# Full-row matmuls ahead of 32-row score units, and two element operations moved to other engines

## The chip, the cores and the metric

The kernel runs on one core of a Trainium2 chip. The metric is device time in microseconds, the median of repeated runs. Before the change it is 265.24 us (three runs, 265.1 to 265.26). The profile comes from one further execution.

## What is computed

Eight batches (B = 8) of 128 x 128 values go through a Sinkhorn balancing, attention with 16 heads of 8 features, a modulated matrix product, and a top-1 mixture-of-experts block with a shared expert. Everything has to be float32-accurate. Cut to its core:

```python
def reference(x, fside_BxS_0, cond_1024, ...):
    plan = sinkhorn(x, fside_BxS_0, cond_1024)        # 31 steps, per batch
    q, k, v = proj(plan, Wq, bq), proj(plan, Wk, bk), proj(plan, Wv, bv)
    scores = einsum('bhqd,bhkd->bhqk', q, k) * scale  # 16 heads, d = 8
    x = x + (softmax(scores) @ v) @ Wo.T + bo
    h = modulated(x, cond_1024, weight)
    return x + h + moe(layernorm(h))                  # routed experts + shared expert
```

The function `modulated` stands for a 128 x 128 product with a weight scaled per batch, and `moe` for routing to one of eight experts plus a shared one, added to its input.

## The kernel before

The program is written by hand, one instruction stream per engine, with semaphores between them; no scheduler reorders it. A loop of 31 Sinkhorn steps runs until about 103.7 us of the profiled execution. Then come the projections, the attention stage, and the expert part.

The attention stage is a software pipeline over steps s = 0 to 31, two steps to a batch b. The engines' loops have the same s, and each takes its part of several batches at once:

- `scores(b, l, u)` (L683): unit u covers four heads of one batch, 32 units in all, two to a step. It is one f32 matmul with 32 rows of the array (rows 32l to 32l+31) and 512 columns, out of `qT` and `k_head`, into one of three PSUM banks. It waits for `max_done` of the unit three before.
- `row_max` (L971, VectorE): the negated maximum of each score row, into `neg_max`.
- `max_transpose(b)` (L713): transposes `neg_max` into bank 7. `max_copy` (L979, VectorE) copies 16 x 128 of it into `max_rows`, and SyncE's queue writes that in four DMAs into `q_pad` (L366), so that the second product subtracts the maximum.
- `shifted_scores` (L695), five steps later (LAG = 5): for two units, eight f32 matmuls with 32 rows and 128 columns out of `k_pad` and `q_pad` (L708), into banks 3 to 5. ScalarE takes the exponential of each bank (L574) into `probsT`.
- `weighted(b)` (L721): sixteen f32 matmuls of 128 rows by 32 columns (L730), which give the weighted values and, in a column of ones, the sums of the exponentials. ScalarE copies them to `o_pad` (L582), and SyncE's queue moves them in eight DMAs into `oT_raw` and `den` (L375).
- `normalized(b)` (L985, VectorE): waits for these DMAs (`o_in`), takes the reciprocal of `den` (L987), and multiplies `oT_raw` by it into `oT_sb` (L991).
- `output(b)` (L735) multiplies by Wo, `residual(b)` (L993, VectorE) adds x, `modulated(b)` (L742) follows, then statistics and normalization.

SyncE's loop over b issues first the four `q_pad` DMAs of batch b-1, then the eight `o_pad` DMAs of batch b-3. GpSimd makes `k_head` (L484) and `v_pad` (L491) for the batches to come in a fixed order. An f32 matmul leaves two records and two weight loads in the trace, one for each half of its passes, so 32 score units are 64 records.

Of the kernel before, what the change touches and what calls it, by code (L numbers as in the profile page):

```python
# [51 lines left out]
def adaln_attn_ffn(nc, x, xT, r, c, wqT, wkT, wvT, woT, bias_cols, bv, bo, modT, router, gate_up, down, zero_row,  # L52
                   token_rows, out):
    with ExitStack() as ctx:
# [339 lines left out]
        def _(pool):  # L394
# [82 lines left out]

            pool.wait_ge(const2_made, 3)
            for b in range(1, B + 2):
# [13 lines left out]

# [23 lines left out]
        def _(act):  # L517
# [65 lines left out]

            def h_copy(b):

                act.wait_ge(h_mm, b + 1)
                if b == 0:
                    act.wait_ge(dnorm_ready, 1)
                nc.scalar.activation(h_sb[:, b, :], bank[6][:, 0:P], ACT.Copy,  # L589
                                     scale=dnorm[:, b:b + 1]).then_inc(h_ready, 1)  # L590

            for s in range(2 * END):
                for unit in t_units(s):
                    probs(*unit)
                b, part = divmod(s, 2)
                if part == 0 and of_batch(b - 7):
                    h_copy(b - 7)
                if part == 1 and of_batch(b - 3):
                    o_copy(b - 3)
                    if b - 3 == B - 1:  # L600
                        root(act, 0)
# [31 lines left out]
        def _(pe):  # L633
# [48 lines left out]

            def scores(b, l, u):  # L683
# [6 lines left out]
                if u >= S_BANKS:  # L690
                    pe.wait_ge(max_done, u - S_BANKS + 1)
                group = slice(ROWS * l, ROWS * l + ROWS)
                mm(bank[u % S_BANKS][:], qT[group, b, :], k_head[group, b % 2], start=True, stop=True).then_inc(s_mm, 1)  # L693

            def shifted_scores(units):  # L695
                for b, i, u in units:
# [6 lines left out]
                    if u >= T_BANKS:  # L703
                        pe.wait_ge(prob_done, u - T_BANKS + 1)
                for l in range(LAYERS):
# [7 lines left out]
            def max_transpose(b):  # L713
                pe.wait_ge(max_done, HG * (b + 1))
                if b == 0:
                    pe.wait_ge(v_made, 1)
                if of_batch(b - 5):
# [159 lines left out]
        def _(dve):  # L877
# [101 lines left out]
            def max_copy(b):  # L979
                dve.wait_ge(rows_mm, b + 1)  # L980
                if b >= 2:
                    dve.wait_ge(max_in[b % 2], 16 * LAYERS * (b // 2))
                v.tensor_copy(max_rows[:, b % 2, :], bank[7][0:H, 0:P]).then_inc(max_rows_made, 1)

            def normalized(b):  # L985
                dve.wait_ge(o_in[b % 2], 16 * 2 * LAYERS * (b // 2 + 1))
                v.reciprocal(den[:, b % 2], den[:, b % 2]).then_inc(den_ready, 1)  # L987
                dve.wait_ge(den_ready, b + 1)
                if b >= 2:
                    dve.wait_ge(y_mm, b - 1)  # L990
                v.tensor_tensor(oT_sb[:, b % 2], oT_raw[:, b % 2], den[:, b % 2], ALU.mult).then_inc(oT_ready, 1)  # L991
# [33 lines left out]
            for s in range(2 * END):  # L1025
# [6 lines left out]
                if part == 0:  # L1032
                    if of_batch(b - 6):
                        residual(b - 6)
                    if of_batch(b - 1):
                        max_copy(b - 1)
                else:
                    if of_batch(b - 4):
                        normalized(b - 4)
# [146 lines left out]
```

## Time and profile before

| what | us |
|---|---|
| median of three runs | 265.24 |
| the profiled execution | 265.84 |
| its span in the profile | 264.1 |
| busy in the span: TensorE / VectorE / ScalarE / GpSimd | 175.1 / 143.9 / 70.3 / 102.6 |
| score units L693, 64 records | 28.6 |
| shifted scores L708, 256 records | 27.7 |
| row maxima L975, 32 | 20.6 |
| weighted sums L730, 256 records | 13.5 |

Busy shares are averages over stages with different limits, so they don't say what bounds the attention stage, from about 112 to 191 us. For that one reads the chain of waits (from the last instruction back to what released it), the busy time and granted TensorE clock by stretch, and the timeline of single steps. A granted clock of 1.00 is 2.4 GHz, 0.50 is 1.2 GHz. SPq is SyncE's DMA queue, PEld the weight load of TensorE.

### The profile page before, as it was taken

The page shows a single profiled execution, that of the slowest core. Times are in us where ns is not written, and L with a number is a line of the kernel's source. Part 1 is how long each engine was busy: PE and PEld are TensorE (multiplying, and loading weights), DVE is VectorE, ACT ScalarE, POOL GpSimd, SP SyncE. Part 2 cuts the span into 40 slices and gives each one's busy share as a digit, 9 for nine tenths or more (in the row PEclk, how much of TensorE's full clock was granted, in tenths as well). Part 3 has the DMA queues.
Part 4 walks back from the last instruction along what each step waited for, and adds up shares of the span by engine and source line. Part 5 has one row for each costly group of instructions (what it writes and reads, how often), then busy time and mean ns, then how long its engine had stood idle before and what let it go on. Part 6 is the DMA issues. An engine that isn't in the chain of part 4 may idle for free.

```text
span 264.1 us, 7329 instructions
## 1 busy us (share of the span) xinstructions
PE 175.1 (66%) x2440; PEld 140.3 (53%) x2440; DVE 143.9 (54%) x522; ACT 70.3 (27%) x213; POOL 102.6 (39%) x253
## 2 busy tenths in 40 slices
PE   0126656666666565989997687959454898996710
PEld 0125555555555555654885566747343457885500
DVE  5676766676667667456455444222565865553200
ACT  3930100101101002400343433533412222663300
POOL 7344334333343346862111100100011047887884
PEclk9999999999999999977577675865555599999985
DMA  7795542000000000032000000000000215334433
GB/s 187 242 358 37 35 36 31 0 0 0 0 0 0 0 0 1 19 88 57 2 15 21 13 21 23 21 16 21 24 5 1 80 20 131 51 41 42 38 31 30
DMA packets 14898, 11.49 MB, mean 43 GB/s; under 512 B 2740, under 2 KB 13876, under 8 KB 14628
## 3 DMA queue, kind: packets, MB, share of 16 engines
q1 hardware_dynamic: 11204, 8.81, 14.5%
q0 software_dynamic: 2640, 1.98, 6.5%
q10 hardware_dynamic: 1040, 0.52, 0.7%
q8 instruction: 8, 0.13, 0.2%
q14 instruction: 6, 0.05, 0.1%
HBM read 7.03 MB, written 3.02 MB: 38 GB/s over the span
## 4 chain that ended last, share of the span: by engine, by line
issue 26%; PE 23%; POOL 22%; SPq 16%; DVE 4%; POOLq 4%; DMA 3%; ACT 1%; DVEq 0%
SPq L375 11%; POOL out_dram L511 8%; PE bank L693 4%; SPq L366 4%; PE bank L770 4%; PE bank L708 3%; POOL u_now L433 3%; POOL u_diff L437 2%; POOL u_diff L435 2%; POOL u_prev L442 2%; POOL block_rows L501 2%; PE bank L730 2%; DMA modT_sb<-modT_dram 2%; PE bank L664 1%; POOLq L431 1%
## 5 line engine op out<-in xcount | busy, mean ns | idle before, releaser
L649 PE MATMUL bank<-inv,kr 128*128 128x1 bf16 (+1 forms) x744 | 24.8, 166 | 22.8 <-DVE inv L931 16.7
L649 PEld LDWEIGHTS bank<-inv,kr 128*128 128x128 bf16 x744 | 22.2, 104 | 25.4 <-DVE inv L931 19.2
L693 PE MATMUL bank<-k_head,qT 32*128 32x512 f32 x64 | 28.6, 868 | 2.3 <-DVE neg_max L975 2.2
L708 PE MATMUL bank<-q_pad,k_pad 32*128 32x128 f32 x256 | 27.7, 378 | 3.5 <-DMA q_pad<-max_rows 3.3
L975 DVE TENSOR_REDUCE neg_max<-bank 128x4 f32<-128x512 f32 x32 | 20.6, 683 | 14.1 <-PE bank L693 14.1
L574 ACT ACTIVATE kcT<-bank 128x512 f32<-128x512 f32 x32 | 17.4, 595 | 39.4 <-PE bank L708 39.4
L708 PEld LDWEIGHTS bank<-q_pad,k_pad 32*128 32x128 f32 x256 | 23.9, 273 | 5.3 <-DMA q_pad<-max_rows 3.7
L545 ACT ACTIVATE moved_each<-bank 128x8 f32<-128x8 f32 x31 | 5.5, 177 | 76.2 <-PE bank L658 76.2
L511 POOL DMA_INDIRECT out_dram<-block_out,scatter_index x15 | 23.6, 1576 | 4.6 <-issue 4.6
L649 PE MATMUL bank<-inv,kcT 128*128 128x1 bf16 (+1 forms) x744 | 24.3, 165 | 0.0
L934 DVE TENSOR_TENSOR inv<-inv 128x8 f32<-128x8 f32 x124 | 21.0, 169 | 4.3
L433 POOL TENSOR_TENSOR u_now<-r_sb,inv 128x8 f32<-128x8 f32 x31 | 7.2, 232 | 41.4 <-DVE inv L931 39.6
L649 PEld LDWEIGHTS bank<-inv,kcT 128*128 128x128 bf16 x744 | 22.5, 104 | 0.5
L926 DVE TENSOR_TENSOR_SCAN sums<-bank,floor 128x32 f32<-128x32 f32 x62 | 13.8, 223 | 15.1 <-PE bank L649 15.1
L501 POOL DMA_INDIRECT block_rows<-token_rows_dram,gather_index x15 | 14.7, 979 | 18.8 <-DVE gather_index L1107 14.6
L987 DVE RECIPROCAL den<-den 128x128 f32<-128x128 f32 x8 | 7.6, 953 | 25.9 <-DMA den<-o_pad 25.9
L491 POOL COPY v_pad<-v_sb 128x128 f32<-128x128 f32 x8 | 3.3, 414 | 39.9 <-PE bank L730 38.6
L658 PE MATMUL bank<-moved,ones_bf 128*128 128x8 bf16 x31 | 5.9, 189 | 16.3 <-POOL moved L441 16.3
L931 DVE RECIPROCAL inv<-sums 128x8 f32<-128x8 f32 x62 | 12.6, 203 | 2.1
L730 PE MATMUL bank<-kcT,v_pad 128*32 128x128 f32 x256 | 13.5, 378 | 0.4 <-ACT h_sb L589 0.4
L658 PEld LDWEIGHTS bank<-moved,ones_bf 128*128 128x128 bf16 x31 | 3.3, 105 | 18.9 <-POOL moved L441 18.9
L693 PEld LDWEIGHTS bank<-k_head,qT 32*128 32x128 f32 x64 | 7.9, 240 | 8.7 <-DVE neg_max L975 5.1
(190 smaller groups left out, 333.0 us busy)
## 6 DMA issues: line engine op xcount, KB each, us to landing
gu_sb<-gate_up_dram SPq DMA_DIRECT2D x1, 2304.0 KB, 10.3
down_sb<-down_dram SPq DMA_DIRECT2D x1, 1152.0 KB, 12.6
out_dram<-zero_row_dram SPq DMA_DIRECT2D x1, 960.0 KB, 36.0
token_rows_dram<-rows SPq DMA_DIRECT2D x2, 258.0 KB, 3.9
xT_sb<-xT_dram ACTq DMA_DIRECT2D x1, 512.0 KB, 5.1
x_sb<-x_dram SPq DMA_DIRECT2D x2, 256.0 KB, 4.6
q_pad<-qT SPq DMA_DIRECT2D x8, 64.0 KB, 2.1
k_pad<-kT SPq DMA_DIRECT2D x8, 64.0 KB, 2.1
```

What stands on the lines that cost most here:

```text
L375: sp.dma_start(t[ROWS * l:ROWS * l + ROWS, m % 2, :], o_pad[row:P:STEP, m % 2, l, :]).then_inc(o_in[m % 2], 16)
L433: g.tensor_tensor(u_now[:], r_sb[:], inv[:, 1, 0, :], ALU.mult).then_inc(u_taken, 1)
L501: g.indirect_dma_start(out=block_rows[:, j, :], out_offset=None, in_=token_rows, in_offset=bass.IndirectOffsetOnAxis(gather_index[:, j:j + ...
L511: g.indirect_dma_start(out=out, out_offset=bass.IndirectOffsetOnAxis(scatter_index[:, j:j + 1], 0), in_=block_out[:, j, :], in_offset=None ...
L574: nc.scalar.activation(probsT[:, u % RING], bank[T_BANK + u % T_BANKS][:].rearrange("p (l q) -> p l q", l=LAYERS), ACT.Exp).then_inc(prob_ ...
L649: last = mm(out[:, COLS * b:COLS * b + PARTS - k], upper(matrix[:, k, b, :]), upper(inv[:, side, 0:PARTS - k, b:b + 1]).rearrange("p k b - ...
L693: mm(bank[u % S_BANKS][:], qT[group, b, :], k_head[group, b % 2], start=True, stop=True).then_inc(s_mm, 1)
L708: last = mm(bank[T_BANK + u % T_BANKS][:, P * l:P * l + P], k_pad[rows_i, l, b, :], q_pad[rows_i, l, b, :], start=True, stop=True)
L730: last = mm(bank[6][ROWS * i:ROWS * i + ROWS, P * l:P * l + P], v_pad[:, b % 2, HG * l + i].rearrange("p d s -> p (d s)"), probsT[:, (HG * ...
L926: v.tensor_tensor_scan(sums[:, side].rearrange("p b k -> p (b k)"), bank[2 * side][:, 0:COLS * B], floor[:].rearrange("p b k -> p (b k)"), ...
L934: v.tensor_tensor(inv[:, side, k, :], inv[:, side, k - 1, :], upper(inv[:, side, k - 1, :]), ALU.subtract).then_inc(ready, 1)
L975: v.tensor_reduce(neg_max[:, b % 2, HG * l:HG * l + HG], bank[u % S_BANKS][:].rearrange("p (i k) -> p i k", i=HG), AX.X, ALU.max, negate=T ...
```

## The change

Three things change.

1. `filler(out)` is a bf16 matmul on all 128 rows: weights `ones_bf` (128 x 128), moving operand the upper halves of `kr` for four batches (512 columns), written into the bank that the next real matmul overwrites. One stands in `scores` ahead of each of the 32 units, behind the unit's waits. In `shifted_scores` one stands ahead for each unit of batches 6 and 7 (`b >= B - LAG // 2`), eight in all, two ahead of each group of eight L708 matmuls.
2. `normalized` is split. The reciprocal stays on VectorE (`denominators`). The product goes to GpSimd, at the end of its loop body, whose range is extended so that batches 4 to 7 get theirs.
3. `max_copy` goes from VectorE to ScalarE, at even steps behind the exponentials. `max_transpose(b)` now waits for the copy of batch b-1.

```diff
--- before.py
+++ after.py
@@ -475,8 +475,15 @@
             g.affine_select(out=before[:], in_=before[:], compare_op=ALU.is_ge, fill=0.0, base=-1,
                             pattern=[[1, E], [-1, E]], channel_multiplier=0).then_inc(dispatch_made, 1)
 
+            def normalized(b):
+
+                pool.wait_ge(den_ready, b + 1)
+                if b >= 2:
+                    pool.wait_ge(y_mm, b - 1)
+                g.tensor_tensor(oT_sb[:, b % 2], oT_raw[:, b % 2], den[:, b % 2], ALU.mult).then_inc(oT_ready, 1)
+
             pool.wait_ge(const2_made, 3)
-            for b in range(1, B + 2):
+            for b in range(1, B + 5):
                 if of_batch(b):
                     pool.wait_ge(k_made, b // HB + 1)
                     if b >= 2:
@@ -490,7 +497,9 @@
                         pool.wait_ge(o_mm, m - 1)
                     g.tensor_copy(v_pad[:, m % 2, :, :, 0], v_sb[:, m, :].rearrange("p (h d) -> p h d", h=H)
                                   ).then_inc(v_padded, 1)
-
+                m = b - 5
+                if of_batch(m):
+                    normalized(m)
             pool.wait_ge(h_ready, B)
             g.tensor_tensor(y_sb[:], x2[:], h_sb[:], ALU.add).then_inc(rest_ready, 1)
 
@@ -581,6 +590,13 @@
                     act.wait_ge(o_in[b % 2], 16 * 2 * LAYERS * (b // 2))
                 nc.scalar.copy(o_pad[:, b % 2], bank[6][:].rearrange("p (l q) -> p l q", l=LAYERS)).then_inc(o_copied, 1)
 
+            def max_copy(b):
+
+                act.wait_ge(rows_mm, b + 1)
+                if b >= 2:
+                    act.wait_ge(max_in[b % 2], 16 * LAYERS * (b // 2))
+                nc.scalar.copy(max_rows[:, b % 2, :], bank[7][0:H, 0:P]).then_inc(max_rows_made, 1)
+
             def h_copy(b):
 
                 act.wait_ge(h_mm, b + 1)
@@ -593,6 +609,8 @@
                 for unit in t_units(s):
                     probs(*unit)
                 b, part = divmod(s, 2)
+                if part == 0 and of_batch(b - 1):
+                    max_copy(b - 1)
                 if part == 0 and of_batch(b - 7):
                     h_copy(b - 7)
                 if part == 1 and of_batch(b - 3):
@@ -680,6 +698,10 @@
                                   start=True, stop=True)
                     last.then_inc(proj_mm, 1)
 
+            def filler(out):
+
+                mm(out, ones_bf[:], upper(kr[:, 0, 0:HB, :]), start=True, stop=True)
+
             def scores(b, l, u):
                 if l == 0:
                     if b:
@@ -689,6 +711,7 @@
                     pe.wait_ge(q_made, b // HB + 1)
                 if u >= S_BANKS:
                     pe.wait_ge(max_done, u - S_BANKS + 1)
+                filler(bank[u % S_BANKS][:])
                 group = slice(ROWS * l, ROWS * l + ROWS)
                 mm(bank[u % S_BANKS][:], qT[group, b, :], k_head[group, b % 2], start=True, stop=True).then_inc(s_mm, 1)
 
@@ -702,6 +725,8 @@
                         pe.wait_ge(q_made, 2)
                     if u >= T_BANKS:
                         pe.wait_ge(prob_done, u - T_BANKS + 1)
+                    if b >= B - LAG // 2:
+                        filler(bank[T_BANK + u % T_BANKS][:])
                 for l in range(LAYERS):
                     for b, i, u in units:
                         rows_i = slice(ROWS * i, ROWS * i + ROWS)
@@ -714,6 +739,8 @@
                 pe.wait_ge(max_done, HG * (b + 1))
                 if b == 0:
                     pe.wait_ge(v_made, 1)
+                else:
+                    pe.wait_ge(max_rows_made, b)
                 if of_batch(b - 5):
                     pe.wait_ge(x2_ready, b - 4)
                 nc.tensor.transpose(bank[7][:, 0:P], neg_max[:, b % 2, :], ident[:]).then_inc(rows_mm, 1)
@@ -976,19 +1003,9 @@
                                 bank[u % S_BANKS][:].rearrange("p (i k) -> p i k", i=HG), AX.X, ALU.max,
                                 negate=True).then_inc(max_done, 1)
 
-            def max_copy(b):
-                dve.wait_ge(rows_mm, b + 1)
-                if b >= 2:
-                    dve.wait_ge(max_in[b % 2], 16 * LAYERS * (b // 2))
-                v.tensor_copy(max_rows[:, b % 2, :], bank[7][0:H, 0:P]).then_inc(max_rows_made, 1)
-
-            def normalized(b):
+            def denominators(b):
                 dve.wait_ge(o_in[b % 2], 16 * 2 * LAYERS * (b // 2 + 1))
                 v.reciprocal(den[:, b % 2], den[:, b % 2]).then_inc(den_ready, 1)
-                dve.wait_ge(den_ready, b + 1)
-                if b >= 2:
-                    dve.wait_ge(y_mm, b - 1)
-                v.tensor_tensor(oT_sb[:, b % 2], oT_raw[:, b % 2], den[:, b % 2], ALU.mult).then_inc(oT_ready, 1)
 
             def residual(b):
                 dve.wait_ge(y_mm, b + 1)
@@ -1032,11 +1049,9 @@
                 if part == 0:
                     if of_batch(b - 6):
                         residual(b - 6)
-                    if of_batch(b - 1):
-                        max_copy(b - 1)
                 else:
                     if of_batch(b - 4):
-                        normalized(b - 4)
+                        denominators(b - 4)
                     if of_batch(b - 7):
                         statistics(b - 7)
                 if s == 2 * (B + 3) - 1:
```

The order on TensorE at the start of the attention stage, units 0 to 3 and the value projection (L679). Before:

```order
L693 MATMUL bank0<-k_head,qT 128x512 [waits q_made,k_first]
L693 MATMUL bank1<-k_head,qT 128x512
L693 MATMUL bank2<-k_head,qT 128x512
L693 MATMUL bank0<-k_head,qT 128x512 [waits max_done]
L679 MATMUL bank7<-wvT_sb,planT 128x128 x4
L679 MATMUL bank6<-wvT_sb,planT 128x128 [waits k_made]
L679 MATMUL bank6<-wvT_sb,planT 128x128 x3
```

Now (L703 is the filler, L716 the score unit, L697 the value projection):

```order
L703 MATMUL bank0<-kr,ones_bf 128x512 [waits q_made,k_first]
L716 MATMUL bank0<-k_head,qT 128x512
L703 MATMUL bank1<-kr,ones_bf 128x512
L716 MATMUL bank1<-k_head,qT 128x512
L703 MATMUL bank2<-kr,ones_bf 128x512
L716 MATMUL bank2<-k_head,qT 128x512
L703 MATMUL bank0<-kr,ones_bf 128x512 [waits max_done]
L716 MATMUL bank0<-k_head,qT 128x512
L697 MATMUL bank7<-wvT_sb,planT 128x128 x4
L697 MATMUL bank6<-wvT_sb,planT 128x128 [waits k_made]
L697 MATMUL bank6<-wvT_sb,planT 128x128 x3
```

Between any two score units there is now a matmul on all rows, and the first three units, which stood side by side, are parted.

The order on GpSimd where batches 5 to 7 get their masked keys (`k_head`). Before:

```order
L484 TENSOR_TENSOR k_head<-kT,quad 128x512 [waits s_mm,k_made]
L491 COPY v_pad<-v_sb 128x128 [waits o_mm,v_made]
L484 TENSOR_TENSOR k_head<-kT,quad 128x512 [waits s_mm,k_made]
L491 COPY v_pad<-v_sb 128x128 [waits o_mm,v_made]
L484 TENSOR_TENSOR k_head<-kT,quad 128x512 [waits s_mm,k_made]
L491 COPY v_pad<-v_sb 128x128 [waits o_mm,v_made] x3
```

Now:

```order
L491 TENSOR_TENSOR k_head<-kT,quad 128x512 [waits s_mm,k_made]
L498 COPY v_pad<-v_sb 128x128 [waits o_mm,v_made]
L483 TENSOR_TENSOR oT_sb<-oT_raw,den 128x128 [waits den_ready]
L491 TENSOR_TENSOR k_head<-kT,quad 128x512 [waits s_mm,k_made]
L498 COPY v_pad<-v_sb 128x128 [waits o_mm,v_made]
L483 TENSOR_TENSOR oT_sb<-oT_raw,den 128x128 [waits den_ready]
L491 TENSOR_TENSOR k_head<-kT,quad 128x512 [waits s_mm,k_made]
L498 COPY v_pad<-v_sb 128x128 [waits o_mm,v_made]
L483 TENSOR_TENSOR oT_sb<-oT_raw,den 128x128 [waits y_mm,den_ready]
L498 COPY v_pad<-v_sb 128x128 [waits o_mm,v_made]
```

The product into `oT_sb` now stands behind each `v_pad` and ahead of the next `k_head`, and waits for the reciprocal.

## Rows read from the trace of the kernel before

**Rows 1.** Windows: three stretches; columns as in the first line
```profile
core 0: us, PE busy (x) PEld busy (x) DVE busy (x) ACT busy (x) POOL busy (x), PEclk, DMA share, GB/s
111.90:134.20 22.30, 21.50 (x135) 14.52 (x135) 12.25 (x21) 3.94 (x7) 6.99 (x20) 0.65 0.18 47
134.20:165.40 31.20, 24.99 (x302) 19.83 (x302) 15.28 (x29) 11.38 (x21) 4.37 (x7) 0.72 0.07 19
165.40:190.90 25.50, 18.56 (x203) 15.27 (x199) 8.41 (x27) 10.65 (x21) 0.83 (x2) 0.63 0.07 21
```

**Rows 2.** Chain of waits, 134 to 186 us: start, length, what
```profile
134.22 0.59 ACT o_pad L582
134.83 0.52 SPq L375
...
139.85 0.54 SPq L366
...
173.60 1.53 DMA q_pad<-max_rows
...
185.36 0.59 ACT o_pad L582
185.97 0.47 SPq L375
```

**Rows 3.** Timeline, SyncE's queue in the tail: start, length, what
```profile
178.56 0.59 SPq L375 DMA_DIRECT2D den<-o_pad  x1
...
180.52 0.47 SPq L375 DMA_DIRECT2D oT_raw<-o_pad  x1
...
184.85 0.59 SPq L375 DMA_DIRECT2D den<-o_pad  x1
```

**Rows 4.** Windows between changes of the granted clock (PEclk)
```profile
115.24:118.65 3.41, 3.41 (x18) 3.19 (x18) 1.37 (x3) 0.00 (x0) 1.37 (x2) 0.50 0.38 96
118.65:122.07 3.42, 3.42 (x12) 1.40 (x11) 2.92 (x6) 0.00 (x0) 0.45 (x1) 1.00 0.40 105
122.07:135.72 13.65, 13.65 (x115) 10.49 (x114) 5.83 (x11) 3.84 (x7) 3.30 (x5) 0.50 0.02 6
135.72:142.55 6.83, 5.82 (x84) 3.90 (x78) 4.16 (x8) 3.83 (x7) 1.32 (x2) 1.00 0.07 20
...
173.27:210.80 37.53, 24.36 (x160) 18.40 (x161) 19.81 (x70) 10.02 (x18) 2.34 (x1) 0.50 0.09 25
```

**Rows 5.** Timeline, TensorE where shapes change; PEld is the weight load
```profile
109.55 0.19 PEld L671 LDWEIGHTS bank<-planT,wqT_sb 128*128 128x128 f32 x1 [0.24 <-ACT planT L554]
...
111.93 1.13 PE L693 MATMUL bank<-k_head,qT 32*128 32x512 f32 x6
...
113.83 1.12 PE L693 MATMUL bank<-k_head,qT 32*128 32x512 f32 x2 [0.77 <-DVE neg_max L975]
...
114.88 3.20 PEld L679 LDWEIGHTS bank<-wvT_sb,planT 128*128 128x128 f32 x16 [0.76 <-issue]
114.88 3.49 PE L679 MATMUL bank<-wvT_sb,planT 128*128 128x128 f32 x16
```

**Rows 6.** Timeline, TensorE's steps, at half clock, the last at full
```profile
129.37 0.47 PE L719 MATMUL bank<-ident,neg_max 128*128 128x128 f32 x1
...
129.78 1.22 PE L693 MATMUL bank<-k_head,qT 32*128 32x512 f32 x2
...
132.22 1.94 PE L730 MATMUL bank<-kcT,v_pad 128*32 128x128 f32 x32
...
138.04 1.08 PE L730 MATMUL bank<-kcT,v_pad 128*32 128x128 f32 x32
```

**Rows 7.** Timeline, bf16 matmuls of 56 to 8 columns at half clock
```profile
205.56 0.39 PE L802 MATMUL bank<-one_hot,ones_bf 128*128 128x56 bf16 x7
```

**Rows 8.** Groups by line: count, busy us, mean ns, idle before
```profile
L991 DVE TENSOR_TENSOR oT_sb<-oT_raw,den 128x128 f32<-128x128 f32 x7 | 2.0, 292 | 0.2
L589 ACT ACTIVATE h_sb<-bank,dnorm 128x128 f32<-128x128 f32 x5 | 1.8, 366 | 1.8 <-PE bank L749 1.8
...
L453 POOL TENSOR_TENSOR x_sb<-x_sb,bo_row 128x128 f32<-128x128 f32 x8 | 3.7, 458 | 0.6
```

## The prediction

> **What bounds the kernel now.** I read the chain of waits first, then the granted clock by stretch, then single steps in the timeline. The reader should see three parts in the attention stage. From 111.9 to 134.2 us TensorE is the bound: it is busy 21.5 of 22.3 us [rows 1], and the chain runs through it until ScalarE's first copy of weighted sums at 134.22 [rows 2]. From 134.83 the chain lies on SyncE's queue: each batch issues eight copies out of o_pad (0.59 us each, about 0.64 apart) and four into q_pad (0.54), some 7.4 us a batch, and between 134.83 and 173.6 us it hardly pauses (60 issues; the first of each kind and the transfer that ends the series stand in [rows 2]). TensorE is busy 25 of 31.2 us there [rows 1], so it has about 6 us to spare over four batches. In the tail it matters again: the shifted scores of batch 7 wait for a transfer until 175.13, and the last o_pad group starts only at 185.97, after the copy at 185.36 [rows 2]. SyncE stands idle there for 1.37 us ahead of 180.52 and 0.53 us ahead of 185.97 [rows 3], 1.9 us together. Everything later follows this stage and should move with it.
>
> **The clock.** Rows of stretches [rows 4]: TensorE is busy all of 13.65 us from 122.07 on and has half its clock (1.2 GHz), though score units and the 32-row products of L708 fill it. Ahead of that it had the full clock (2.4 GHz) for 3.4 us with score units alone, and lost it. It had gained it after the value products of L679 (all 128 rows), and gains it again at 135.72 after the first weighted sums (L730, all 128 rows). So 32-row work, however dense, doesn't keep it, and full-row work brings it back. The fillers are full-row work, which speaks for the change. The Trainium skill (page "TensorE: Matmul & The Clock Gate", section "What's actually happening") says that the clock gate follows how busy TensorE has been; by it alone the busy stretch would have been at full clock, and the changed kernel, which is busier, would be at full clock throughout (rival B, 272.6). The row of 13.65 us disagrees.
>
> **What a filler costs.** It isn't shown in the trace. Seven bf16 matmuls with 224 columns in all take from 205.56 to about 205.8 at half clock [rows 7], about 1.1 ns a column with their small fixed costs; 512 columns are then 0.45 to 0.57 us at half, 0.22 to 0.28 at full. I take 0.45 and 0.22. Forty of them (32 in scores, 8 in the shifted scores of batches 6 and 7) are 9 to 18 us of matmul.
>
> **What it takes away** is larger. Now neighbouring units run beside one another, because they lie on different rows: the first three units (six records) together take 1.13 us, and one unit alone takes 1.12 [rows 5]. At half clock two units and eight products of L708 go in 2.44 us, from 129.78 to 132.22 [rows 6]. A matmul on all 128 rows between two units parts them. At half clock the 32-row unit alone is 1.7 us (two records of 0.85, twice the full-clock 0.43), so a unit with its filler is at least 0.85 + 0.22 = 1.07 us at full and 1.7 + 0.45 = 2.15 at half.
>
> **The change of shape costs too.** The single unit starts at 113.83 and the value products at 114.88 [rows 5]: 1.05 us for 0.85 us of streaming, so 0.2 us is lost where 32 rows follow or precede 128. The weight loads show why: within 128x128 work they run ahead (0.19 us each, 0.43 apart, at 109.55), ahead of L679 the loader is idle 0.76 us and starts with the matmul [rows 5]. Each unit now has two such changes. I take 0.35 us a unit at full, 0.45 at half; bounds are 0 and 0.6. A unit is then 1.4 us at full and 2.6 at half. The Trainium skill (same page, "Step-by-step: what each phase is for") says that TensorE pulls weight loads ahead where rows don't conflict or the background buffer takes them; if that held across shapes the unit would be 1.07 us (rival D). The load ahead of L679 disagrees.
>
> **Front, units 0 to 15 until the first weighted sums (now 22.2 us).** All at half: 16 x 2.6 + 3.7 for the values (3.49 in [rows 5] and an edge) + 3 x 0.6 for the transpose of L719 (0.47 in [rows 6] and its edges) + 3 x 0.4 where L708 outlasts the unit beside it (an estimate: a pair with L708 takes 2.44 us now, its units 1.7 and an edge) + 2.3 weighted sums = 50.6 us. All at full: 16 x 1.4 + 1.9 + 1.2 + 0.6 + 1.3 = 27.4 us. By [rows 4] score units lost the clock even while they overlapped, and a filler is a short piece of full-row work beside L679 or L730. So I take full clock for the first 3.3 us and, after the value products have brought it back, for 6.8 us, as long as the stretch from 135.72 on. A microsecond at full does 50.6 / 27.4 = 1.85 us of the half-clock sum; 10.1 us do 18.7, 31.9 remain, 42 in all, against 22.2: **+19.8 us**.
>
> **Middle, four batches until the fifth weighted sums (now 31.2 us).** A batch is, at full, four units (5.6), L708's tails 0.4, a transpose 0.5, L749 and L740 0.8 (each is one product like L679's eight, 0.44 us at half and 0.22 at full, with an edge), weighted sums 1.3 (1.08 in [rows 6]): 8.6 us. At half it is 10.4 + 0.8 + 0.6 + 1.3 + 2.2, some 15. SyncE's 7.4 us are then hidden and TensorE is the bound. Every batch now holds L730, L708, and four fillers; it has more full-row work than a batch of before, and L730 brought the clock back at 135.72 [rows 4]. I take full clock from the first weighted sums on, with 0.8 us of stray waits: 4 x 8.6 + 0.8 = 35.2, **+4.0 us**. At half all through it would be +29.
>
> **Tail (now 25.5 us).** There are no score units; two fillers stand ahead of each pair of L708 units. At full clock L708, L740 and L730 take about half their time of now (L730 1.08 us instead of 1.94, [rows 6]), SyncE's idle stretches vanish in the best case (-1.9 us), and the fillers cost 8 x 0.4 us, most of it behind waits for transfers. I take **-1.0**; bounds -1.9 and, at half clock, where the fillers cost 8 x 0.9, some +5.
>
> **The two moves.** VectorE loses its copy of maxima (L983) and its product (L991, 0.29 us) in each batch [rows 8]. ScalarE gets a 16x128 copy; its 128x128 copy is 0.37 us [rows 8], so up to 0.4, and its queue is mostly waiting. It stands behind the exponentials of the same step, which TensorE has issued before the transpose anyway. GpSimd's 128x128 product is 0.46 us [rows 8] against 0.29, with a hop between engines. Behind the waiting product stand k_head, of two batches on, and v_pad; both are asked for a step or more later, which covers a wait of some us for the copies of den. At the end of the stage, where nothing else is queued, one product of 0.29 us leaves VectorE's row and one of 0.46 stands beside it. I take 0 for both moves; bounds -0.5 and +1.
>
> **The sum.** 19.8 + 4.0 - 1.0 = +22.8 us on the profiled execution's 265.84 (span 264.1). That run is 0.6 us over the median of the three runs, 265.24, so against the median: **288.0 us**.
>
> **Rivals.**
> A (forecast): the front is mostly at half clock, the rest at full. 280 to 297; chance 0.43.
> B: the fillers hold the full clock everywhere, but units are serial with lost load time: +5.2 + 3.2 - 1.0 = +7.4, so 272.6 (268 to 279). For it: full-row work brought the clock back at 118.65 and 135.72 [rows 4]. Against it: score units alone lost it at 122.07, and the filler is the smaller part of each unit. Chance 0.22.
> C: TensorE doesn't get the clock back in the middle either: +19.8 + 29 + 5 would be 319; with one to three of four batches at half, 298 to 315. For it: from 173.27 us on the clock of before stays at half [rows 4] although L730 runs twice. Chance 0.15.
> D, on the other side: the fillers hold the clock and their weight loads are hidden. The unit is 1.07 us, the front 27.4 - 16 x 0.33 = 22.1 us, which is level with now; SyncE stays the bound in the middle; the tail gives 1.3 to 1.9. That is 263.5 (262.5 to 264.6). It decides for faster once a unit with filler costs under about 1.07 us; a cover that the trace doesn't show at any change of shape. Chance 0.15.
> E: the clock is held and the gains are used up by 0.05 us a unit, or the fillers change nothing: 264.7 to 265.8. Chance 0.05.
>
> **How the numbers follow.** Faster is D, same is E (within 0.2%, about what a measurement of this kernel can tell from no change), slower is A, B and C. A, B, D and E hold 0.85; the range from 262.5 to 300 takes them in and leaves out C's upper part and the edges, about 0.18.
>
> **What would show it.** Right: the L703 row near 0.2 us beside it a score row of two records in sequence, no pair of score units starting together; first copy of o_pad near 154 instead of 134.2; granted clock near 0.5 from about 129 on and near 1 once weighted sums run; SyncE no longer on the chain in the middle. Wrong: the clock at 1.0 from 112 to 134 with the first copy near 140 (B) or 134 (D); score units that start beside their neighbour's filler; a pause of TensorE behind ScalarE's copy or GpSimd's product, which would make the moves the cost instead.

## The result and the profile after

The change makes the kernel slower: 292.1 us median of four runs (288.3 to 295.3) against 265.2 us before, a ratio of 1.090 with a 95% interval of 1.082 to 1.097. The ratio rests on the two shorter times, 288.31 and 290.16 us; the two longer ones, 294.06 and 295.26 us, had a lower mean granted clock (0.832 and 0.840 against 0.851 and 0.853). The forecast was 288.0 us in a range of 262.5 to 300. The profiled execution is one of the longer of the four, 294.06 us (span 292.3), so its stages add up to more than the median's difference. The four times lie 7 us apart, those of before 1.1 us (3.9 us in 23 more runs).

I measure the stage by ScalarE's copies into o_pad, which end each batch's weighted sums. **Front** is the first TensorE instruction of the stage until the first copy, **middle** until the fifth, **tail** until the eighth, **rest** until the end of the span.

| us | start | front | middle | tail | rest |
|---|---|---|---|---|---|
| before | 111.93 | 22.3 | 31.3 | 19.9 | 78.7 |
| after | 112.29 | 38.6 | 39.2 | 21.9 | 80.3 |
| difference | +0.4 | +16.3 | +7.9 | +2.0 | +1.6 |

The sum is +28.2 us, as the spans have it. These are the copies of the changed kernel that part the stage and its batches (the first, second, third, fifth and eighth; before, the first was at 134.22 and the eighth at 185.36 [rows 2]):

```profile
150.90 0.59 ACT L591 COPY o_pad<-bank 128x512 f32<-128x512 f32 x1 [0.68 <-PE bank L757]
...
163.24 0.59 ACT L591 COPY o_pad<-bank 128x512 f32<-128x512 f32 x1 [0.68 <-PE bank L757]
...
170.60 0.59 ACT L591 COPY o_pad<-bank 128x512 f32<-128x512 f32 x1 [0.28 <-PE bank L757]
...
190.12 0.59 ACT L591 COPY o_pad<-bank 128x512 f32<-128x512 f32 x1 [1.41 <-PE bank L757]
...
211.98 0.59 ACT L591 COPY o_pad<-bank 128x512 f32<-128x512 f32 x1 [1.28 <-PE bank L757]
```

And these are the windows of the three stages after, which answer to [rows 1]:

```profile
core 0: us, PE busy (x) PEld busy (x) DVE busy (x) ACT busy (x) POOL busy (x), PEclk, DMA share, GB/s
112.30:150.90 38.60, 38.60 (x148) 16.66 (x148) 12.45 (x18) 4.58 (x11) 7.01 (x20) 0.63 0.10 27
150.90:190.10 39.20, 37.15 (x318) 20.66 (x317) 15.18 (x24) 12.15 (x25) 5.64 (x10) 0.76 0.06 15
190.10:212.00 21.90, 20.95 (x197) 14.77 (x197) 2.58 (x6) 8.11 (x18) 1.92 (x5) 0.59 0.06 16
```

The first number is the stretch, the second TensorE's busy time. In the front it is busy without a gap, 38.60 of 38.60 us, at nearly the clock of before (0.63, before 0.65). So the front is longer because there is more to do on TensorE in a row, not because it waits. In the middle it is busy 37.15 of 39.20 us, where it was busy 25 of 31.2.

The chain of work that ended last and the groups of the profile's page say who pays. Before, TensorE (PE) had 23% of that chain and SyncE's queue (SPq) 16%. Now (a line of the chain's shares, then groups with count, busy us, mean ns and idle time; L716 is the score unit, L703 the filler, L1002 the row maxima):

```profile
PE 44%; issue 22%; POOL 17%; SPq 4%; DMA 3%; POOLq 3%; DVE 3%; ACT 1%; DVEq 0%
...
L716 PE MATMUL bank<-k_head,qT 32*128 32x512 f32 x64 | 49.9, 869 | 0.0
L1002 DVE TENSOR_REDUCE neg_max<-bank 128x4 f32<-128x512 f32 x32 | 22.1, 690 | 45.9 <-PE bank L716 45.9
...
L703 PE MATMUL bank<-kr,ones_bf 128*128 128x512 bf16 x40 | 19.6, 509 | 0.0
...
L703 PEld LDWEIGHTS bank<-kr,ones_bf 128*128 128x128 bf16 x40 | 4.4, 114 | 22.4 <-issue 19.7
```

The same 64 score records cover 49.9 us where they covered 28.6, though one lasts as long as before (869 against 868 ns). They no longer lie on top of each other. The filler's loader stands idle 19.7 us "on issue" over 40 loads, about half a microsecond each: its weights weren't loaded beside the 32-row work ahead of them. The timeline shows one unit at full and at half clock:

```profile
112.29 0.40 PE L703 MATMUL bank<-kr,ones_bf 128*128 128x512 bf16 x1
112.61 1.12 PE L716 MATMUL bank<-k_head,qT 32*128 32x512 f32 x2
113.67 0.40 PE L703 MATMUL bank<-kr,ones_bf 128*128 128x512 bf16 x1
...
138.42 0.61 PE L703 MATMUL bank<-kr,ones_bf 128*128 128x512 bf16 x1
138.95 2.07 PE L716 MATMUL bank<-k_head,qT 32*128 32x512 f32 x2
140.96 0.61 PE L703 MATMUL bank<-kr,ones_bf 128*128 128x512 bf16 x1
```

A unit starts every 1.38 us at full clock (112.29 to 113.67) and every 2.54 us at half (138.42 to 140.96). Before, three units went in 1.13 us [rows 5].

The clock by stretch, cut where it changes, answers to [rows 4]:

```profile
109.03:115.86 6.83, 6.80 (x16) 2.30 (x15) 2.93 (x4) 2.75 (x6) 5.86 (x21) 0.99 0.24 62
115.86:122.69 6.83, 6.83 (x20) 3.64 (x19) 2.07 (x3) 0.00 (x0) 1.21 (x2) 0.51 0.36 95
122.69:129.51 6.82, 6.82 (x20) 2.10 (x18) 3.46 (x5) 0.26 (x1) 0.98 (x2) 0.99 0.00 1
129.51:163.65 34.14, 34.14 (x184) 16.32 (x182) 9.16 (x13) 6.92 (x15) 3.32 (x7) 0.50 0.02 5
163.65:184.13 20.48, 18.43 (x186) 10.22 (x185) 8.97 (x14) 7.78 (x17) 4.02 (x8) 1.00 0.07 20
184.13:208.02 23.89, 23.89 (x199) 16.33 (x198) 5.16 (x11) 7.69 (x16) 1.92 (x5) 0.50 0.05 14
```

For 34.14 us TensorE has no gap and half its clock (1.2 GHz). It gets the full clock back only at 163.65, after the second weighted sums:

```profile
149.98 0.85 PE bank L757 x16
150.83 0.54 PE bank L703
151.37 2.00 PE bank L716 x2
...
161.31 1.86 PE bank L757 x32
163.18 0.48 PE bank L703
163.66 1.05 PE bank L716 x2
```

L757 is the weighted sums. The chain now runs through TensorE here, with hardly anything else on it. SyncE's issues, which filled it from 134.83 on before [rows 2], are off it until 208.18.

### The profile page after: what moved, and what is told of

It reads as the page before. It is cut to its first block, busy times and chain, and to the rows that moved or that the text cites. A ratio compares the mean times of both kernels' runs of the same rounds, so it can differ in the third digit from the quotient of the medians.

```text
span 292.3 us, 7411 instructions
## 1 busy us (share of the span) xinstructions
PE 208.8 (71%) x2480; PEld 144.5 (49%) x2480; DVE 141.2 (48%) x506; ACT 71.8 (25%) x221; POOL 106.3 (36%) x261
## 4 chain that ended last, share of the span: by engine, by line
PE 44%; issue 22%; POOL 17%; SPq 4%; DMA 3%; POOLq 3%; DVE 3%; ACT 1%; DVEq 0%
PE bank L716 13%; PE bank L733 6%; PE bank L703 5%; POOL out_dram L520 5%; PE bank L757 4%; SPq L375 3%; PE bank L797 3%; POOL u_now L433 2%; POOL u_diff L437 2%; POOL u_diff L435 2%; POOL u_prev L442 2%; POOL block_rows L510 2%; DMA modT_sb<-modT_dram 2%; PE bank L767 1%; PE bank L682 1%
## 5 line engine op out<-in xcount | busy, mean ns | idle before, releaser
L716 PE MATMUL bank<-k_head,qT 32*128 32x512 f32 x64 | 49.9, 869 | 0.0
L1002 DVE TENSOR_REDUCE neg_max<-bank 128x4 f32<-128x512 f32 x32 | 22.1, 690 | 45.9 <-PE bank L716 45.9
L703 PE MATMUL bank<-kr,ones_bf 128*128 128x512 bf16 x40 | 19.6, 509 | 0.0
L716 PEld LDWEIGHTS bank<-k_head,qT 32*128 32x128 f32 x64 | 12.0, 233 | 11.3 <-issue 11.3
L703 PEld LDWEIGHTS bank<-kr,ones_bf 128*128 128x128 bf16 x40 | 4.4, 114 | 22.4 <-issue 19.7
L491 POOL TENSOR_TENSOR k_head<-kT,quad 128x512 f32<-128x512 f32 x7 | 7.3, 1040 | 18.6 <-PE bank L716 18.6
## 6 DMA issues: line engine op xcount, KB each, us to landing
gu_sb<-gate_up_dram SPq DMA_DIRECT2D x1, 2304.0 KB, 10.4
```

The lines of the kernel that those rows point to most:

```text
L703: mm(out, ones_bf[:], upper(kr[:, 0, 0:HB, :]), start=True, stop=True)
L1002: v.tensor_reduce(neg_max[:, b % 2, HG * l:HG * l + HG], bank[u % S_BANKS][:].rearrange("p (i k) -> p i k", i=HG), AX.X, ALU.max, negate=T ...
```

## The experiments

Stage times are measured as above, on each kernel's profiled execution. "Clock" is the mean granted clock of the front and of the middle.

| kernel | median us | ratio to before (95%) | front | middle | tail | clock |
|---|---|---|---|---|---|---|
| before | 265.0 to 265.2 | 1 | 22.3 | 31.3 | 19.9 | 0.65, 0.72 |
| changed | 292.1 | 1.090 (1.082 to 1.097) | 38.6 | 39.2 | 21.9 | 0.63, 0.76 |
| e1 moves only | 265.0 | 0.999 (0.996 to 1.002) | 21.9 | 30.5 | 20.6 | 0.77, 0.78 |
| e2 fillers only | 289.9 | 1.098 (1.091 to 1.104) | 35.9 | 39.1 | 20.2 | 0.68, 0.77 |
| e3 tail fillers only | 265.5 | 0.999 (0.996 to 1.003) | 21.8 | 30.7 | 20.6 | 0.77, 0.78 |
| e4 8 columns | 294.0 | 1.106 (1.101 to 1.112) | 37.1 | 43.4 | 19.1 | 0.56, 0.58 |
| e5 own rows | 264.5 | 0.998 (0.995 to 1.001) | 20.4 | 28.5 | 21.9 | 0.86, 0.86 |
| e6 paired | 262.9 | 0.993 (0.991 to 0.995) | 19.8 | 29.1 | 20.3 | 1.00, 0.94 |
| e7 two fillers each | 280.8 | (four times, 277.4 to 284.3) | 29.4 | 34.4 | 19.8 | 1.00, 1.00 |
| e8 sums by ScalarE's queue | 269.1 | 1.014 (1.009 to 1.019) | 22.4 | 33.3 | 23.0 | 0.65, 0.62 |
| e9 paired, 8 columns | 266.7 | 1.006 (1.002 to 1.010) | 23.8 | 28.5 | 21.0 | 0.65, 0.87 |
| e10 one filler a pair | 262.6 | 0.992 (0.988 to 0.996) | 21.0 | 29.9 | 20.3 | 0.84, 0.83 |
| e11 changed, paired | 262.5 | 0.989 (0.985 to 0.994) | 19.8 | 29.1 | 19.7 | 1.00, 0.94 |
| e12 e11, sums by GpSimd's queue | 251.4 | 0.950 (0.947 to 0.953) | 19.8 | 23.6 | 16.3 | 1.00, 1.00 |

### Which part of the change costs

**e1**: the changed kernel without fillers.

```diff
-                filler(bank[u % S_BANKS][:])
...
-                    if b >= B - LAG // 2:
-                        filler(bank[T_BANK + u % T_BANKS][:])
```

> The changed kernel without its 40 fillers; the product on GpSimd and the copy of maxima on ScalarE stay. Theory (fillers are the whole cost, as the prediction has it): 264.7 to 266.2 us, against 265.2 of before, SyncE's queue still on the chain in the middle, front 22.2 us. Rival (the new waits carry part of the +24 us: GpSimd's product delays k_head, or the transpose waits for ScalarE's copy): 268 us or more, with TensorE or GpSimd waiting on one another on the chain.

Measured 265.0 us, no change. The two moves together cost and gain nothing that 12 runs can tell.

**e2**: the kernel before with all 40 fillers and neither move.

```diff
+                filler(bank[u % S_BANKS][:])
...
+                    if b >= B - LAG // 2:
+                        filler(bank[T_BANK + u % T_BANKS][:])
```

> The kernel of before with the 40 fillers and nothing else. Theory: within the scatter of the changed kernel, 287 to 296 us. Rival (fillers and moves cost by working together, since the moves add waits on engines that the slower TensorE already delays): 270 to 283 us.

Measured 289.9 us. Its interval overlaps that of the changed kernel, and e1 shows no cost of the moves, so the fillers are the whole cost.

**e3**: the kernel before with only the eight fillers of the tail.

```diff
+                    if b >= B - LAG // 2:
+                        filler(bank[T_BANK + u % T_BANKS][:])
```

> The kernel of before with only the eight fillers ahead of the shifted scores of batches 6 and 7. Theory: this work stands partly behind waits for transfers and the clock may come back earlier, so 263.5 to 266 us. If in the changed kernel's tail the fillers are what made it 3.1 us longer, this run shows it: 268 to 270 us. If the tail there is only longer for its half clock, this run is within 1 us of before.

Measured 265.5 us, no change. The clock of its tail was 0.83 (before 0.67), and the tail isn't shorter: 20.6 us against 19.9. What ends last there isn't TensorE: SyncE's issues are 63% of the chain between 165 and 192 us. The cost is all in the 32 fillers among the score units.

### Parting or streaming

**e4**: the kernel before with 32 fillers of 8 instead of 512 columns, in the scores alone. The diff is against the filler of e2.

```diff
-                mm(out, ones_bf[:], upper(kr[:, 0, 0:HB, :]), start=True, stop=True)
+                mm(out[:, 0:8], ones_bf[:], upper(kr[:, 0, 0, 0:8]), start=True, stop=True)
```

> The kernel of before with a filler of 8 instead of 512 columns ahead of each of the 32 score units (none in the tail). It keeps what parts neighbouring units and the two changes of shape, and takes nearly all of the filler's own streaming away. Theory (parting and change of shape are most of the cost, 1.2 of 1.4 us a unit at full clock and 2.15 of 2.6 at half): 278 to 290 us. Rival (the streaming of the fillers is the cost): 266 to 272 us.

Measured 294.0 us, above even the theory's range: the fillers without their columns cost 4 us more than with them. The timeline of its first units:

```profile
112.69 1.12 PE L698 MATMUL bank<-k_head,qT 32*128 32x512 f32 x2
113.75 0.18 PE L685 MATMUL bank<-kr,ones_bf 128*128 128x8 bf16 x1
113.86 1.12 PE L698 MATMUL bank<-k_head,qT 32*128 32x512 f32 x2
114.91 0.18 PE L685 MATMUL bank<-kr,ones_bf 128*128 128x8 bf16 x1
```

A unit takes 1.16 us at full clock (113.75 to 114.91) with hardly any filler in it. The other 0.22 us of the changed kernel's 1.38 is the filler's streaming. At half clock the same spacing is 2.12 us (121.41 to 123.53). The windows of front and middle:

```profile
112.60:149.70 37.10, 37.10 (x150) 17.90 (x149) 13.00 (x21) 3.99 (x8) 6.17 (x14) 0.56 0.11 28
149.70:193.00 43.30, 41.25 (x318) 25.73 (x317) 17.39 (x32) 11.34 (x21) 4.35 (x7) 0.58 0.05 14
```

TensorE is busy throughout and the clock is lower than with the full fillers (0.56 and 0.58 against 0.63 and 0.76). So the columns are not the cost. They pay part of it back through the clock. What costs is that a matmul on all rows stands between two units.

**e5**: the kernel before with 32 fillers of 512 columns, each on its unit's own 32 rows.

```diff
+                filler(bank[u % S_BANKS][:], group)
...
+                mm(out, ones_bf[group, :], upper(kr[group, 0, 0:HB, :]), start=True, stop=True)
```

> The kernel of before with a filler of 512 columns ahead of each score unit, but on the unit's own 32 rows instead of all 128. It streams as much as the changed kernel's 32 fillers and parts no neighbours, since the rows next to it stay free. Theory (the cost is that units no longer run beside one another): 265 to 271 us, pairs of units still starting together. Rival (what costs is the filler's columns and its own weight load, whatever rows it has): 278 us or more.

Measured 264.5 us, no change from before and a little under the theory's range. Three fillers and three units start together:

```profile
112.84 0.41 PE L685 MATMUL bank<-kr,ones_bf 32*128 32x512 bf16 x3
113.08 1.04 PE L698 MATMUL bank<-k_head,qT 32*128 32x512 f32 x6
```

With rows left free to the neighbour, 32 extra streams of 512 columns are hidden. These fillers are bf16 and load weights of their own, so neither the change of type nor one more load is by itself what cost. The front had the clock at 0.86, but that is one trace, and the same program in front gave 0.65 before and 0.77 in e3. Over the whole span the ten runs had 0.867 on average and the 23 of before 0.861, so it isn't shown that extra columns on 32 rows help the clock.

### Keeping the pair together

**e6**: the kernel before with 32 fillers of 512 columns, both fillers of a step ahead of its two units, for which the waits of both units come first.

```diff
-                for unit in s_units(s):
-                    scores(*unit)
+                units = s_units(s)
+                for sb_, l_, u_ in units:
+                    scores_wait(sb_, l_, u_)
+                    filler(bank[u_ % S_BANKS][:])
+                for unit in units:
+                    scores(*unit)
```

> The kernel of before with the same 32 full-row fillers of 512 columns, but both of a step stand ahead of its two score units, so that the two units follow each other directly. The filler work is that of the changed kernel and only half of the partings is left. Theory: a pair takes about 2.07 + 0.9 us at half clock instead of 5.1, so 270 to 280 us. Rival (a change of shape costs, pairing gives nothing back): 287 us or more.

Measured 262.9 us: 0.7% faster than before, and better than the theory's range, which had assumed half clock. Here are its first steps and the window of its front:

```profile
112.67 0.62 PE L685 MATMUL bank<-kr,ones_bf 128*128 128x512 bf16 x2
113.22 1.13 PE L699 MATMUL bank<-k_head,qT 32*128 32x512 f32 x4
114.28 0.40 PE L685 MATMUL bank<-kr,ones_bf 128*128 128x512 bf16 x1
```

```profile
112.70:132.40 19.70, 17.57 (x149) 8.77 (x149) 11.99 (x21) 3.79 (x7) 6.19 (x14) 1.00 0.20 53
```

Two units (four records) take 1.13 us together, and the step with its fillers 1.61 us (112.67 to 114.28), where the changed kernel needs 2 x 1.38. The clock is full until 151.15 us. Units and fillers are those of e2 (without its eight of the tail, which cost nothing); their order and the wait ahead of the pair are all that differs, and it is worth 27 us, the clock that came with it included.

**e7**: the kernel before with two fillers ahead of each unit, parting as in the changed kernel.

```diff
+                filler(bank[u % S_BANKS][:])
+                filler(bank[u % S_BANKS][:])
```

> The kernel of before with two full-row fillers ahead of each score unit, none in the tail. Asks if more full-row work holds the full clock in the front and the middle. Theory of the prediction (full-row share decides, and one filler is too little): with two the clock is full for more of the front and the middle, 280 to 290 us although each unit is 0.22 us longer at full clock. Rival (the clock stays at half for as long as now, and a unit is 3.0 us there): 296 to 306 us.

Measured 280.8 us, as the theory of the prediction has it. Twice the fillers cost 9 us less than one each. In the profiled execution (277.4 us, the shortest of the four) the clock is full through front and middle:

```profile
112.60:142.10 29.50, 29.50 (x165) 11.77 (x165) 13.04 (x22) 3.90 (x9) 6.22 (x15) 1.00 0.14 36
142.10:176.50 34.40, 32.35 (x334) 17.03 (x334) 18.28 (x29) 11.31 (x23) 4.49 (x7) 1.00 0.06 17
```

It also prices rival B, which had +5.2 and +3.2 us. Without its second filler (0.22 us a unit) the front at full clock would be 29.4 - 16 x 0.22 = 25.9 us, 3.6 more than before, and the middle 34.4 - 3.5 = 30.9, level with before. That is an estimate from one execution. By it the change would have cost some 3 us instead of 27 if the clock had been held, and the rest comes from doing the parted work at half clock. The 3 us are net of what the clock gives back: against e6, which is paired and at 1.00 and 0.94, the same estimate makes the parting some 8 us (25.9 and 30.9 against 19.8 and 29.1).

**e9**: e6 with 8 columns in each filler.

```diff
-                mm(out, ones_bf[:], upper(kr[:, 0, 0:HB, :]), start=True, stop=True)
+                mm(out[:, 0:8], ones_bf[:], upper(kr[:, 0, 0, 0:8]), start=True, stop=True)
```

> As the paired kernel (both fillers ahead of the two score units of a step), with 8 instead of 512 columns. The paired kernel held the full clock from 110.19 to 151.15 us in its trace. Theory (the columns of the fillers on all rows hold the clock, the pairing only keeps the units together): without them the clock falls in the front as before the change, and the time is 264.5 to 268 us. Rival (pairing or the wait in front of the pair is what gained 0.7%): 262 to 263.5 us and full clock in the front.

Measured 266.7 us, 0.6% slower than before, as the theory has it, and the clock of the front is back at 0.65. So e6's gain over the kernel before goes with the columns and the clock, and not with the pairing or the wait in front of it. Against e4, which has the same 32 short fillers between the units, pairing is worth 27 us again (294.0 to 266.7), here with hardly any streaming in the fillers.

**e10**: the kernel before with one filler of 512 columns ahead of each pair; the second unit keeps its own wait.

```diff
-                for unit in s_units(s):
-                    scores(*unit)
+                for n, unit in enumerate(s_units(s)):
+                    scores(*unit, n == 0)
...
+                if first:
+                    filler(bank[u % S_BANKS][:])
```

> One full-row filler of 512 columns ahead of each pair of score units instead of two, and the second unit keeps its own wait. Theory: half the filler work holds the clock for less of the front, but saves 0.2 us and the early wait for the second maximum in each step: 262 to 265 us. Rival (the clock needs both): 265 us or more, with the front at half clock as in the kernel before.

Measured 262.6 us, the same as with two. The clock of the front is between those of e9 and e6 (0.84).

**e11**: the changed kernel, all 40 fillers and both moves, with the diff of e6 on top.

> The changed kernel whole (40 fillers, product on GpSimd, copy of maxima on ScalarE), with both fillers of a step ahead of its two score units instead of one ahead of each. Theory (the parting of the pair is what made the change slower; all else is near nothing): 261.5 to 264.5 us, faster than before the change. Rival (the moves hurt once TensorE keeps its clock, since its transpose waits for ScalarE's copy): 266 us or more.

Measured 262.5 us, 1.1% faster than before. What made the change slow is where its fillers stand.

### What bounds the kernel once the clock is held

**e8**: the kernel before, with the den half of each o_pad group issued from ScalarE's queue, behind its copy.

```diff
-                        for row, t in ((0, oT_raw), (MAX_ROW, den)):
...
+                        act.dma_start(den[ROWS * l:ROWS * l + ROWS, (b - 3) % 2, :],
+                                      o_pad[MAX_ROW:P:STEP, (b - 3) % 2, l, :]).then_inc(o_in[(b - 3) % 2], 16)
```

> The kernel of before, no filler, with the four transfers of each batch that fill the sums (the den half of the o_pad group) issued from ScalarE's queue behind its own copy instead of SyncE's. SyncE then issues 8 instead of 12 transfers a batch, 4.8 instead of 7.4 us. Theory (SyncE's queue bounds the middle, as the prediction read it, TensorE having about 6 us to spare over four batches): 257 to 263 us, with TensorE on the chain in the middle. Rival (ScalarE's four issues of 0.6 us delay the exponentials and the gain is given back): 264 us or more.

Measured 269.1 us, 1.4% slower, as the rival has it. ScalarE's timeline after the first weighted sums:

```profile
134.11 0.58 ACT L581 COPY o_pad<-bank 128x512 f32<-128x512 f32 x1 [0.84 <-PE bank L735]
134.72 2.78 ACTq L603 DMA_DIRECT2D den<-o_pad  x4
137.61 1.08 ACT L573 ACTIVATE kcT<-bank 128x512 f32<-128x512 f32 x2 [2.92 <-issue]
```

Four issues take 2.78 us, the next exponentials stand behind them (2.92 us idle on issue), and the next weighted sums wait for those. TensorE is busy 29.3 of 33.3 us in the middle at clock 0.62. SyncE is off the chain there, but TensorE itself, at that clock, has only 4 us to spare.

**e12**: e11 with the same transfers issued from GpSimd's queue, one loop turn later, behind k_head and v_pad. They have semaphores of their own (`d_in`), for which the reciprocal and the next copy into o_pad wait; SyncE keeps the other half. The diff shows the issues alone.

```diff
...
+                m = b - 4
+                if of_batch(m):
+                    pool.wait_ge(o_copied, m + 1)
+                    if m >= 2:
+                        pool.wait_ge(oT_ready, m - 1)
+                    for l in range(LAYERS):
+                        g.dma_start(den[ROWS * l:ROWS * l + ROWS, m % 2, :], o_pad[MAX_ROW:P:STEP, m % 2, l, :]
+                                    ).then_inc(d_in[m % 2], 16)
...
```

> The changed kernel with both fillers ahead of the pair (262.45 us), and the den half of each o_pad group issued from GpSimd's queue instead of SyncE's, which issues 8 instead of 12 transfers a batch. In that kernel's trace SyncE's issues make up over half of the chain from 112 to 195 us. Theory (with the clock held TensorE has room, so the queue is the bound there, and half of the last group of 5 us is saved too): 254 to 260 us. Rival (GpSimd's issues are slow or come late behind k_head and v_pad, so the sums arrive no earlier): 262 us or more, with GpSimd's queue on the chain.

Measured 251.4 us: 5.0% faster than before, 11 us under e11 and below the theory's range. The middle takes 23.6 us instead of 29.1, the tail 16.3 instead of 19.7. The chain of e11 had SyncE's queue on it for 41% (L375) and 12% (L366) between 112 and 195 us. In e12 SyncE's queue is off it until the last batch, at 172.32. The middle runs through TensorE and the row maxima (the longer pieces of 128 to 136 us):

```profile
128.48 0.68 DVE neg_max L1017
129.21 0.40 PE bank L713
130.71 1.01 PE bank L768 x32
132.93 0.45 PE bank L727 x2
```

In the tail GpSimd's own issues are on it (156.30 to 158.46 and 166.69 to 168.85 us). In the middle GpSimd has room for them (its timeline):

```profile
137.64 2.16 POOL L507 DMA_DIRECT2D den<-o_pad  x4 [0.44 <-ACT o_pad L601]
139.82 0.47 POOL L484 TENSOR_TENSOR oT_sb<-oT_raw,den 128x128 f32<-128x128 f32 x1
140.24 1.04 POOL L492 TENSOR_TENSOR k_head<-kT,quad 128x512 f32<-128x512 f32 x1
```

This is the kernel to keep: faster than both. Not tried: the same queue without fillers, and ScalarE's queue with the clock held. So how much of e8's loss was ScalarE and how much the clock stays open.

## Why the prediction was right or wrong

The forecast, rival A, is the case that came, and 288.0 us is 1.4% below the median. That the total is so close is in part luck: the front was forecast 3.5 us too long, the middle 3.9 and the tail 4.8 us too short.

- **Price of a unit: right.** 1.4 and 2.6 us were forecast, 1.38 and 2.54 measured. Its parts hold too: 0.22 us of filler streaming at full clock and 0.42 at half (1.38 - 1.16 and 2.54 - 2.12, from e4), and 1.16 and 2.12 us for a lone unit with its two changes of shape, forecast as 0.85 + 0.35 and 1.7 + 0.45. The rival that hides the weight loads (D) was far off: the loader stood idle on issue for 19.7 us over 40 fillers. The Trainium skill (page "TensorEngine Tiling (Array Packing)", section "Key Properties") says that a change of the tiling mode, not just of the tile, drains TensorE. The 1.16 us spacing of units whose streaming is 0.85 us agrees. That sentence speaks against this change from the start, and rival D deserved less than its 0.15 for it.
- **Front: +16.3 us, forecast +19.8.** The clock was as forecast: full for 3.6 us (112.3 to 115.86) and 6.8 us (122.69 to 129.51), half for the rest. That it fell so is one execution's: in e2, with the same order on TensorE, it was full until 125.09 without a break. The half-clock sum was too long. 28.2 us at half and 10.4 at full, at 1.85 to one, make 47 us of half-clock work, where I had 50.6.
- **Middle: +7.9 us, forecast +4.0. This step failed.** I took full clock from the first weighted sums on, since those had brought it back at 135.72 [rows 4]. Here they didn't: the clock stayed at half through the whole next batch, came at 163.65 and left again at 184.13. That is 12.3 us for the batch at half (copies at 150.90 and 163.24) and 7.4 for the next at full (170.60), where I had some 15 and 8.6; the last of the four, at half again from 184.13 on, took 11.3 us (178.87 to 190.12). The return of the clock was taken from one row, and it isn't as regular as that. Why one group of weighted sums is followed by the full clock and another isn't remains open.
- **Tail: +3.8 us, forecast -1.0. This term had the wrong sign.** It is +2.0 between the copies, and 7.3 instead of 5.5 us from the last copy to the end of the last issue (211.98 to 219.29; before, 185.36 to 190.88). Batch 6's group held SyncE's queue until 214.20, while the last copy had ended at 212.57, and one issue of that group took 1.69 us instead of 0.59. These are lines of the chain after, then one of the chain before; each DMA line starts with the eighth issue of the last group and lasts until its transfer lands:

```profile
209.33 1.69 SPq L375
...
218.70 1.79 DMA den<-o_pad
```

```profile
190.29 1.80 DMA den<-o_pad
```

  TensorE had mostly half clock there (0.59), which the bound of +5 stands for. The gain I hoped for isn't there at the higher clock either: e3 had 0.83 and no gain, since SyncE's issues and transfers end last.
- **Moves: 0, right** (e1). GpSimd's product stands on the chain once, at the end of the stage (0.46 us at 221.55, where VectorE's took 0.29), which the prediction had named.
- **Where the clock comes from: right in kind.** With more filler columns on all rows the front had more time at full clock, in both orders of the units: e4, e2, e7 give 0.56, 0.68, 1.00, and e9, e10, e6 give 0.65, 0.84, 1.00. One trace each would be little, as 0.65 and 0.77 for the same front (before and e3) show, and the middles of the second three don't follow (0.87, 0.83, 0.94). But the means of all runs over the whole span do: 0.796, 0.847, 0.900 and 0.863, 0.875, 0.902. Why it is so, no run shows. The Trainium skill (page "TensorE: Matmul & The Clock Gate", section "What's actually happening") lets the clock follow how busy TensorE has been. The traces disagree if busy means the profile's busy time: e4 is busy all of 37.10 us at 0.56, e6 17.57 of 19.70 us at 1.00.
- **What bounds the middle: SyncE's queue, right, but shown only with the clock held.** SyncE's queue has 53% of e11's chain between 112 and 195 us. e8 moved the issues and lost, e12 moved them and gained 11 us.
- **What I didn't see** is that the cost lay in the order alone. The prediction says that a full-row matmul between two units parts them; it priced that and didn't ask what the same matmuls would do ahead of the pair. There the step costs 1.61 us instead of 2.77 at full clock.

## What to carry to other kernels

Where small matmuls on different rows run beside one another, a full-row matmul between them cost their overlap here, even with 8 columns; put it ahead of the group. Fillers on all rows did hold the clock here, and that was worth something only where TensorE is on the chain (e6 against e3); look next at what takes its place, here a queue of 0.6 us issues. When issues are moved off a full queue, move them to an engine whose next work nobody waits for, and price what stands behind them.

## What the runs showed that I had not expected

- Filler matmuls without their columns cost more than with them: 294.0 us with 8 columns, 289.9 with 512 (e4, e2), and 280.8 with two of 512 (e7).
- TensorE's busy share didn't tell its clock: 100% busy at 0.56 in e4's front, 89% at 1.00 in e6's.
- A transfer issued by GpSimd held that engine for 0.55 us (2.16 us for four), hardly other than SyncE's 0.59 to 0.64. The Trainium skill (page "DMA: Bandwidth & Descriptors", section "Issuing engines are not separate DMA queues") says that issuing from several engines saves only the issue time, which is usually small beside the transfer. Here the issue time is what was scarce: eight transfers of 16 KB at 0.64 us each are 5 us, and one of them lands about 1.8 us after its issue.
- The same order of work on TensorE had its clock changes at different places: full until 115.86 us in the changed kernel, until 125.09 in e2.
